# Ranking rows with four matrix products per pair instead of nine, and a second PSUM bank for the last pair's queries

### Which function is being tuned?

```python
h = _L0_tok_ref(x, W_in, b_in, W_out, b_out, core_diag)         # (64, 187, 128)
h = h + _L0_attn_ref(_layernorm(h), Q, V)
    # scores = einsum('bnd,hde,bme->bhnm', h, Q, h); softmax; weighted by h; times V
h = h + _L0_ffn_ref(_layernorm(h), gate_w, w1, w2, w3, sw1, sw2)
    # logits = xf @ gate_w.T; wts, idx = top_k(logits, 1); wts = softmax(wts)
    # y = silu(xf @ w1[idx]) * (xf @ w3[idx]) @ w2[idx] + gelu(xf @ sw1.T) @ sw2.T
```

### What does the change do?

For every pair, the ranking's nine products of 8 columns become four: `before` against all three tiles and a fourth tile of zeros (32 columns, it starts the accumulation), then three with `ones` in which tile `t` is broadcast, by a stride of zero, over the columns of all later tiles and of the totals (24, 16 and 8 columns). For the last pair alone, queries 1, 3 and 5 go to a second bank (`mix_ps`), the norm transposes are issued in step 6 rather than 5 and query 0 in step 7 rather than 6, and its third score product (`n == 2`, also in `mix_ps`) waits only for the mixer, not for the values' copies.

```diff
--- before.py
+++ after.py
@@ -229,7 +229,7 @@
         top_i = sb("top_i", [128, RT, 8], U32)
         top_f = sb("top_f", [128, RT])
         is_top = sb("is_top", [128, RT, E])
-        chosen = sb("chosen", [128, RT, E], BF16)
+        chosen = sb("chosen", [128, RT + 1, E], BF16)
         place = sb("place", [128, RT, E])
         place_of = sb("place_of", [128, RT, E])
         place_f = sb("place_f", [128, RT])
@@ -295,7 +295,13 @@
 
         def query_bank(b, j):
 
-            return pT1_ps if isinstance(b, int) and b == 0 and j in (1, 3, 5) else b_ps
+            if j not in (1, 3, 5) or not alone(b):
+                return b_ps
+            return pT1_ps if b == 0 else mix_ps
+
+        def alone(b):
+
+            return isinstance(b, int) and b in (0, PAIRS - 1)
 
         def mix_free(a, u):
 
@@ -739,6 +745,7 @@
             dve.memset(minus_half[:, :], -0.5)
             dve.memset(zero8[:, :], 0.0)
             dve.memset(pooled[:, :], 0.0)
+            dve.memset(chosen[:, RT, :], 0.0)
             dve.memset(oT[:, :, :], 1.0)
             for r in rows:
                 dve.memset(r[:, :, D:IDW], 0.0)
@@ -830,7 +837,7 @@
                                   top_f[:, :].rearrange("p (t o) -> p t o", o=1).to_broadcast([128, RT, E]),
                                   ALU.is_equal).then_inc(s["istop_ok"], 1)
                 wait(dve, s["istop_ok"], e + 1)
-                dve.tensor_tensor(chosen[:, :, :], is_top[:, :, :],
+                dve.tensor_tensor(chosen[:, 0:RT, :], is_top[:, :, :],
                                   valid[:, :].rearrange("p (t o) -> p t o", o=1).to_broadcast([128, RT, E]),
                                   ALU.mult).then_inc(s["chosen_ok"], 1)
 
@@ -845,7 +852,7 @@
                 wait(dve, s["place_ok"], e + 1)
                 dve.tensor_tensor(next_place[:, :], next_place[:, :], d_ps[:, RT * E:RT * E + E],
                                   ALU.add).then_inc(s["next_ok"], 1)
-                dve.tensor_tensor(place_of[:, :, :], place[:, :, :], chosen[:, :, :], ALU.mult)\
+                dve.tensor_tensor(place_of[:, :, :], place[:, :, :], chosen[:, 0:RT, :], ALU.mult)\
                    .then_inc(s["placeof_ok"], 1)
                 wait(dve, s["placeof_ok"], e + 1)
                 dve.tensor_reduce(place_f[:, :], place_of[:, :, :], AX.X, ALU.add).then_inc(s["placef_ok"], 1)
@@ -1083,7 +1090,9 @@
                     if isinstance(b, int) and b == 0:
                         pe.wait_ge(s["attn_weights"], 48)
                 else:
-                    wait(pe, s["qx_ok"], b * 8 + j - (1 if isinstance(b, int) and b == 0 and j < 7 else 0))
+                    wait(pe, s["qx_ok"], b * 8 + j - (1 if alone(b) and j < 7 else 0))
+                    if isinstance(b, int) and b == PAIRS - 1 and j == 1:
+                        pe.wait_ge(s["mix_act"], PAIRS * 16)
                 out = query_bank(b, j)[:, 0:COLS].rearrange("p (b n) -> p b n", b=2)
                 tail, main = (128, 0) if j % 2 == 0 else (0, M1)
                 pe.matmul(out[:, :, main:main + 128], q_sb[:, j, :], mains_of(xnT[p][:, :]), start=True, stop=True)
@@ -1105,8 +1114,9 @@
                 hp, m = divmod(n, 3)
                 if m == 0:
                     wait(pe, s["qx_ok"], c * 8 + 2 * hp + 2)
-                if last_pair(c) and n in (2, 3):
+                if last_pair(c) and n == 2:
                     pe.wait_ge(s["mix_act"], PAIRS * 16)
+                elif last_pair(c) and n == 3:
                     pe.wait_ge(s["xv_ok"], PAIRS)
                 else:
                     wait(pe, s["exp_ok"], scores_free(c, n))
@@ -1172,15 +1182,11 @@
 
                 wait(pe, s["chosen_ok"], e + 1)
                 wait(pe, s["attn_ok"], e * 2 + 3 if not isinstance(e, int) or e + 1 < PAIRS else e * 2 + 2)
+                pe.matmul(d_ps[:, 0:RT * E + E].rearrange("p (t e) -> p t e", e=E), before[:, :], chosen[:, :, :],
+                          start=True, stop=False)
                 for t in range(RT):
-                    for t2 in range(t):
-                        pe.matmul(d_ps[:, t * E:t * E + E], ones[:, :], chosen[:, t2, :],
-                                  start=(t2 == 0), stop=False)
-                    pe.matmul(d_ps[:, t * E:t * E + E], before[:, :], chosen[:, t, :],
-                              start=(t == 0), stop=True)
-                for t in range(RT):
-                    m = pe.matmul(d_ps[:, RT * E:RT * E + E], ones[:, :], chosen[:, t, :],
-                                  start=(t == 0), stop=(t == RT - 1))
+                    m = pe.matmul(d_ps[:, (t + 1) * E:RT * E + E].rearrange("p (t e) -> p t e", e=E), ones[:, :],
+                                  chosen[:, t:t + 1, :].to_broadcast([128, RT - t, E]), start=False, stop=(t == RT - 1))
                 m.then_inc(s["rank_mm"], 1)
 
             def shared_up(k):
@@ -1247,7 +1253,7 @@
                     if n == 6 and runs(d):
                         wait(pe, s["next_ok"], d)
                         heads_T(d, 1)
-                    if n == 7 and isinstance(b, int) and b == 0:
+                    if n == 7 and alone(b):
                         queries(b, 0, 1 - par)
                     if n >= 7 and runs(b):
                         queries(b, n - 6 + (n > 9), 1 - par)
@@ -1255,9 +1261,9 @@
                         weighted(c, 0, par, a)
                     if m < 2 and runs(a):
                         mixer(a, 4 * hp + 1 + m)
-                    if runs(b) and n == (6 if isinstance(b, int) and b == 0 else 5):
+                    if runs(b) and n == (6 if alone(b) else 5):
                         normed_T(b)
-                    if n == 6 and runs(b) and not (isinstance(b, int) and b == 0):
+                    if n == 6 and runs(b) and not alone(b):
                         queries(b, 0, 1 - par)
                     if n == 9 and runs(b):
                         queries(b, 4, 1 - par)
```

### What does the profiler show before the change?

How to read it: one execution, slowest core, us unless ns; L and a number is a source line. 1 busy time by engine, 2 the same in 40 slices (tenths; PEclk the granted TensorE clock), 3 DMA queues, 4 the chain that set the end, 5 groups by cost and what they waited for, 6 DMA issues and landing times.

```text
span 1555.5 us, 39837 instructions
## 1 busy us (share of the span) xinstructions
PE 1525.1 (98%) x11469; PEld 1285.3 (83%) x11470; DVE 1007.5 (65%) x2934; ACT 929.8 (60%) x2131; POOL 867.1 (56%) x1079
## 2 busy tenths in 40 slices
PE   6999999999999999999999999999999999999997
PEld 3788888888888888888888888887778799999997
DVE  4567777677767677777677767678420147777775
ACT  4666666666666666666666666665433345555553
POOL 4555666665666665666665666662120026666665
PEclk9999999999999999999999999999999999999999
DMA  3001000011000011000011000001374323333332
GB/s 128 11 21 36 26 26 27 25 38 35 25 25 27 25 38 35 25 25 27 25 38 35 25 25 27 27 29 49 111 215 136 107 59 47 47 48 48 48 46 28
DMA packets 88129, 71.59 MB, mean 46 GB/s; under 512 B 10112, under 2 KB 79744, under 8 KB 87936
## 3 DMA queue, kind: packets, MB, share of 16 engines
q1 hardware_dynamic: 69616, 57.48, 12.9%
q0 software_dynamic: 17872, 13.01, 5.8%
q10 hardware_dynamic: 576, 0.27, 0.1%
HBM read 39.28 MB, written 32.10 MB: 46 GB/s over the span
## 4 chain that ended last, share of the span: by engine, by line
PE 96%; DVE 2%; ACT 1%; issue 0%; DMA 0%; POOL 0%; POOLq 0%; SPq 0%; ACTq 0%; DVEq 0%
PE side_ps L1059 16%; PE score_ps L1120 15%; PE side_ps L1089 7%; PE bank L1307 6%; PE score_ps L1307 6%; PE bank L1211 5%; PE bank L1140 5%; PE bank L1059 5%; PE side_ps L1090 3%; PE bank L1158 3%; PE bank L1319 3%; PE side_ps L1319 3%; PE score_ps L1195 3%; PE side_ps L1195 3%; PE bank L1162 3%; PE bank L1141 2%
## 5 line engine op out<-in xcount | busy, mean ns | idle before, releaser
L526 POOL TENSOR_TENSOR sq<-xl 128x374 f32<-128x374 f32 x240 | 194.1, 809 | 208.3 <-ACT xl L637 207.7
L1120 PE MATMUL score_ps<-xnT,wide 128*128 128x187 f32 x1512 | 305.3, 324 | 0.0
L895 DVE TENSOR_REDUCE neg_max<-score_ps 128x2 f32<-128x374 f32 x378 | 205.1, 543 | 144.7 <-PE score_ps L1120 135.3
L1120 PEld LDWEIGHTS score_ps<-xnT,wide 128*128 128x128 f32 x1512 | 244.3, 188 | 38.8 <-issue 0.6
L808 DVE COPY wide<-side_ps 128x374 f32<-128x374 f32 x253 | 138.3, 547 | 122.7 <-PE side_ps L1090 116.7
L637 ACT ACTIVATE xl<-side_ps,b_in_sb 128x374 f32<-128x374 f32 x248 | 142.0, 573 | 106.1 <-PE side_ps L1059 103.0
L574 POOL TENSOR_TENSOR z_sum<-z_sum,z 128x374 f32<-128x374 f32 x192 | 186.1, 993 | 14.7 <-ACT z L637 14.4
L609 POOL DMA_INDIRECT out_rows<-h_raw,tile_ids x76 | 118.8, 1563 | 78.4 <-DVE h_raw L1027 65.2
L672 ACT ACTIVATE wide<-score_ps,neg_max 128x187 f32<-128x187 f32 x378 | 136.2, 414 | 43.2 <-DVE neg_max L895 43.1
L1059 PE MATMUL side_ps<-xl,w_in_sb 128*128 128x374 f32 x372 | 154.8, 498 | 0.2
L1089 PE MATMUL side_ps<-xnT,q_sb 128*128 128x256 f32 x506 | 151.5, 381 | 1.5 <-DVE wide L808 0.9
(11 more groups left out here) (180 smaller groups left out, 3405.4 us busy)
## 6 DMA issues: line engine op xcount, KB each, us to landing
xin<-in_xT SPq DMA_DIRECT2D x31, 374.0 KB, 3.1
z<-sorted_rows SPq DMA_DIRECT2D x101, 66.0 KB, 1.8
xn2T_store<-xn2T SPq DMA_DIRECT2D x32, 187.0 KB, 2.9
sq<-xn2T_store SPq DMA_DIRECT2D x31, 192.0 KB, 2.4
h_store<-rows SPq DMA_DIRECT2D x32, 128.0 KB
wide<-in_w SPq DMA_DIRECT2D x16, 256.0 KB, 3.8
w_sb<-in_w SPq DMA_DIRECT2D x1, 2048.0 KB, 9.3
h_store<-rows SPq DMA_DIRECT2D x32, 59.0 KB
```

The lines of the kernel that those rows point to most:

```text
L526: gp.tensor_tensor(sq[i][:, h, :], xl[i][:, h, :], xl[i][:, h, :], ALU.mult).then_inc(s["squared"], 1)
L895: dve.tensor_reduce(neg_max[0:score_rows(n), n % 4, :], scores_in(c, n), AX.X, ALU.max, negate=True)\
L1120: v = pe.matmul(out[:, t, :], q, xnT[p][:, half * HALF:half * HALF + TOK], start=True, stop=True)
```

### What were the times without the change?

| | before |
|---|---|
| median of 3 runs | 1557.29 us (1557.13 to 1559.21) |
| the profiled execution's own time | 1557.31 us |
| its span | 1555.5 us |
| TensorE (PE) busy | 1525.1 us, 98% of the span, 11469 instructions |
| VectorE (DVE) busy | 1007.5 us, 65% |
| ScalarE (ACT) busy | 929.8 us, 60% |
| GpSimd (POOL) busy | 867.1 us, 56% |
| chain that ended last | PE 96%, DVE 2%, ACT 1% |
| mean granted TensorE clock | 0.997 of full speed |

### What was predicted before the run?

TensorE, busy 98% of the span, was taken to bound the kernel. Ranking 3.7 us plus last pair 1.1 us gave 4.8 us, from 1557.3 to 1552.5 us, range 1550.8 to 1555.2 us.

### What happened to the run time?

Run time stayed within half a per cent, down by 0.48%.

| | before | after |
|---|---|---|
| median, five runs each | 1557.74 us (1557.13 to 1559.21) | 1549.84 us (1549.45 to 1552.67) |
| ratio after to before | | 0.9952, 95% interval 0.9938 to 0.9967 |
| the profiled execution's own time | 1557.31 us | 1549.68 us |
| its span | 1555.5 us | 1547.9 us |
| TensorE busy, instructions | 1525.1 us, 11469 | 1519.9 us, 11309 |

The account below looks back on a forecast made before the run.

Parts of the forecast that it names:

- the cost of a ranking product: Ranking in the pair loop: fixed 0.026 us per product up to 32 columns; 0.13 us saved per pair, 3.7 us taken.
- what the last pair would give: Last pair: TensorE idles of 0.7, 0.9 and 0.8 us, 2.4 us at most; half counted, 1.1 us.
- VectorE wouldn't notice: Ranking: places come out no later, and VectorE, 65% busy, is not affected.
- the rival: Ranking: broadcast products cost 0.12 us each, 8 us more over 32 pairs, near 1564 us; slower by over 0.2%: chance 0.06.
- the step that failed: Last pair: of 2.4 us idle at most, part returns through VectorE's long list and the softmax chain; 1.1 us gained.

### Why the prediction missed its range

The time fell by 7.9 us, to 1549.84 us, where 4.8 us and a range of 1550.8 to 1555.2 us were forecast. The direction held, and so did the cost of a ranking product; what the last pair would give was mis-sized, and the startup was left out. The main cause of the gain is a shorter TensorE stream, and it has two parts that add up: four ranking products in place of nine are worth 3.9 us (with the new ranking alone the kernel took 1553.02 us against 1556.88, and the trace without its startup was 3.88 us shorter), and the last pair's idle time is worth 2.5 us (with the last pair's part alone 1554.32 us, and the trace 2.50 us shorter). The remaining 1.2 us of the two profiled executions are the startup, where the change only adds a fill of zeros. The remaining 1.5 us of the medians are put down to it too, but that is argued: those runs have no traces.

**The ranking: right in size.** The forecast said a ranking product costs 0.026 us of the stream whatever its width up to 32 columns, so that five fewer save 0.13 us per pair and about 3.7 us in all. Measured: nine products took 0.23 us, four take 0.11 us, and 28 turns became 3.55 us shorter, 0.127 us each; with the four rankings behind them it is 3.9 us (one of the four gave nothing, as TensorE then waited longer for the normed rows). The Trainium skill, in "TensorE: Matmul & The Clock Gate", section "Wait — 56ns, not 53.3ns?", states that starts of matmuls never come closer than about 25 ns however few the columns. The trace agrees, with a mean of 0.026 us at 8 columns and 0.027 us at 8 to 32. The forecast also said that VectorE wouldn't notice. It was busy for 8.4 us more, and one operation accounts for it: it lasted 0.98 instead of 0.16 us in 12 of the 32 turns. TensorE lost nothing by it, as each of the 28 turns gained the same 0.12 to 0.13 us.

**The broadcast operand: the rival fell.** Had products with a broadcast operand cost 0.12 us each, as the forecast read the gate's products, the kernel would have ended near 1564 us. They start 0.027 us apart. The 0.12 us was misread besides: 0.73 us is the duration of the gate's six products, and from their start to the next group's it is 0.60 us, 0.10 us each, which would have led to about 1562 us.

**The last pair: the step that failed.** The forecast took the idle times of three waits, 0.7, 0.9 and 0.8 us, as 2.4 us at most, and then half of it, 1.1 us, because VectorE's list would give the rest back. This term measured 2.5 us, and both of its sizes were wrong.

First, less came back, and at one of the three waits only. With the order of transposes and queries kept early, the second bank shortened its turn from 25.74 to 24.54 us, 1.20 us. With the wait for the values' copies put back into the changed kernel, that turn grew by 1.03 us. These two were gained whole. The wait for the normed rows was not: with the early order put back it returned with 0.76 us of idle time, and yet its turn grew by 0.23 us only. Counted from start to start it costs about 1.0 us, and the changed kernel has a wait for an exponential and a gap ahead of the head transposes in its place, about 0.8 us together. At their full price the three waits come to about 3.2 us, of which some 0.8 came back, where the forecast had 2.4 us with 1.3 coming back. The three gains, 1.20, 1.03 and 0.23 us, make the 2.46 us that the last pair's part gained alone.

Why the second bank was gained whole is argued from the trace and not isolated. Between the copies of queries 1 and 2 VectorE works through 2.4 us of other operations, and with one bank query 3 waits for the second of these copies. With two banks it goes ahead, and the next copies come in time. VectorE had time to spare there: with two banks and the early order it still sits idle 0.43 us before each of the copies of queries 0 and 1, as it did before the change (0.44 and 0.43 us).

Second, idle time is not the whole price of a wait. The timeline before, around the query that waited 0.93 us:

```profile
1061.87 0.81 PE L1120 MATMUL score_ps<-xnT,wide 128*128 128x187 f32 x4
1063.61 0.70 PE L1089 MATMUL side_ps<-xnT,q_sb 128*128 128x256 f32 x2 [0.93 <-DVE wide L808]
1064.15 0.38 PE L1090 MATMUL side_ps<-xnT,q_sb 128*128 128x118 f32 x2
```

and the same three groups after:

```profile
1056.90 0.81 PE L1130 MATMUL score_ps<-xnT,wide 128*128 128x187 f32 x4
1057.54 0.59 PE L1098 MATMUL side_ps<-xnT,q_sb 128*128 128x256 f32 x2
1057.97 0.38 PE L1099 MATMUL side_ps<-xnT,q_sb 128*128 128x118 f32 x2
```

From the first start to the last it is 2.28 us before and 1.07 us after: the wait cost 1.21 us, 0.28 us more than its idle time. Of these, 0.17 us are the end of the score products, which no longer overlaps what follows (0.81 us long, 0.64 us to the next start), and 0.11 us the longer first query product (0.70 against 0.59 us). The wait for the values' copies shows the same: put back alone it had 0.8 us of idle time and lengthened its turn by 1.03 us. The order of transposes and queries depends on the bank: with two banks the late order gains 0.23 us, and with a single bank it loses 0.7 us (26.42 us for the turn against 25.74 before the change), since query 1 then also waits for the copy of query 0.

**The startup: not in the forecast.** In the profiled execution before, the granted clock was 0.50 from about 37 to 40 us, in that after it was 1.00, and the first gate products came 1.20 us earlier. The runs give no sign that the change did this. The old kernel alone varied from 1555.77 to 1559.85 us over 25 runs, and with the added fill of zeros and nothing else the ratio was 1.0004 (0.9995 to 1.0014). The old kernel's fastest run had a span of 1553.9 us at a mean clock of 0.998, as fast as the traced run with the fill and the full clock (1554.0 us, 0.998). Of eight traces, of eight kernels, four have the half clock there: both that lack the fill and two of the six that have it, too few to say more. The Trainium skill, in "TensorE: Matmul & The Clock Gate", section "What's actually happening", says that the number of slow matmuls at the start differs from run to run of one kernel. That is about the very start; the stretch seen here lies at 37 us, and it too was there in some executions and not in others. So of the 7.9 us, 6.4 us are the change's, and the rest is most likely the startups of few runs: luck, and what carried the time past the lower end of the range. With 3.9 instead of 3.7 and 2.5 instead of 1.1 the sum would have been 6.4 us, 1551.3 us from the median of 1557.7 (1550.9 us from the 1557.3 that the forecast started from): just inside the range. The range of 4.4 us left no room for a startup whose end alone moves by over 4 us, from 112.64 to 117.15 us.

### What carries over to other kernels?

Where TensorE's stream has no gaps, count small products and not their columns: merging them by a wider or a broadcast moving operand pays about 0.026 us for each one that goes, while the merged one stays within the 32 columns tried here. In the cases measured here a wait of TensorE cost its idle time plus 0.2 to 0.3 us for the overlap lost on either side. Whether a wait that is taken away comes back depends on what TensorE needs next: the waits for a query's copy and for the values' copies were gained whole, while three quarters of the wait for the normed rows came back, as an exponential and the heads behind it weren't ready either. Compare traces from a mile post behind the startup when the effect is a few microseconds.

### What did the runs show of the hardware?

- The granted clock can fall to half in the startup of one execution and not of another, after the same idle times of 1.95 and 0.57 us in all eight traces. With the last pair's part alone it stayed at 0.50 from 37 us to 43 us, and the first gate products came at 117.15 us, 4.5 us later than with the fill alone; 1.2 us of these were there already at the first norm transposes, ahead of the stretch (36.69 against 35.51 us). With a single bank for the last pair it fell twice, near 37 us and near 47 us, the second time after an idle time of 1.83 us.
- Matmuls whose moving operand has a stride of zero, 24, 16 and 8 columns wide in bf16, start 0.027 us apart, as those with a plain operand of 8 columns do (0.026 us).
- A VectorE operation that starts just behind one of GpSimd can last as long as that one. The ranking's last operation, 128x3 to int32, is 0.16 us long in every turn of the kernel before, where it starts 0.01 to 0.11 us ahead of GpSimd's sum of `z` (in the last four turns no such sum is near). In the 12 turns of the changed kernel in which it starts 0.02 us behind that sum it lasts 0.98 us, in all others 0.16. With the new ranking alone there are 12 such turns too, with the last pair's part alone none. What the two operations share isn't shown by these runs. One such turn after:

```profile
723.77 0.98 POOL L580 TENSOR_TENSOR z_sum<-z 128x374 f32<-128x374 f32 x1 [0.37 <-ACT z L643]
723.79 0.98 DVE L861 TENSOR_TENSOR place_i<-place_f,pad_far 128x3 int32<-128x3 f32 x1
```
